# Two edge sorts of a graph kernel: ranks by matrix products, one-hots by edge column, runs of 32 scattered inside the sorts

## Chip, cores and metric

One core of a Trainium2 chip. The metric is the device time of one execution in microseconds (us), the median of the runs. The profiled execution is one of the same kernel with the hardware profiler on; its time is the span of its trace.

## What is computed

Two graph layers over 6250 nodes with 256 features and 106250 directed edges (src, dst, a type from 0 to 15). The first is graph attention with two heads of 128, summed by src; the second sums messages by dst, with one weight matrix for each of 16 relations:

```python
h = relu(layernorm(x)); Wh = (h @ W_w + W_b).reshape(N, 2, 128)
e = leaky_relu(s[src] + t[dst])            # s, t: Wh with a_src, a_dst
alpha = exp(e - segment_max(e, src)[src]) / denom[src]
x = x + segment_sum(alpha * Wh[dst], src)
h = relu(layernorm(x)); h_all = einsum('nd,rdo->rno', h, W_r)
deg = maximum(count of edges by (type, dst), 1)
x = x + segment_sum(h_all[type, src] / deg[type, dst], dst) + h @ W0_w.T + W0_b
```

Edges come sorted by dst, not by src. The kernel sorts them itself, on the chip, on every execution.

## The kernel before, in words

Nodes lie in 49 tiles of 128. An edge belongs, for the first layer, to the tile of its src, for the second to that of its dst. Both layers work through groups of 512 slots that belong to one tile only; the sorts bring every edge's number into a slot. The program is a row of blocks; a block begins when all engines have left the one before.

**Sorts** (lines 220 to 530). Edges lie as 125 partitions by 850 columns. Sort 0 (by src tile) and sort 1 (by dst tile) each go through 17 chunks of 50 columns. For a chunk, VectorE writes a one-hot of 49 tiles by 50 columns (`hot_tiles`, L408), scans it into ranks inside the partition (`rank_edges`, L413), and copies the totals out (`total_tiles`, L418). TensorE multiplies the totals by two triangular or full matrices (`count`, L512, L513). VectorE rounds each tile's run up to granules of 8 (GRAN) and accumulates their starts (L424 to L447). GpSimd adds the starts to the ranks (`add_bases`, L276) and masks them by the one-hot (`mask_ranks`, L281), 2450 elements a partition each, and VectorE sums over tiles (`rank_sum`, L451): now each edge has its place in the chunk. Places are split into row and column (L455 to L467), VectorE writes one-hots of 128 rows (`hot_rows`, L475) and of 56 columns (`hot_columns`, L483) for all 50 edge columns at once, GpSimd multiplies the column one-hots by the two halves of the edge's number (`put_values`, L289), TensorE sums 50 products of row one-hot and valued column one-hot in PSUM (`compaction`, L522), and ScalarE moves the result out (`move_packed`, L321). The stages of a chunk are pipelined over chunks by hand: `repeat` runs a list of (lag, stage) pairs on each engine, and an engine runs its list in that order. LayerNorm, transposes and projections of the 49 node tiles run beside on TensorE and ScalarE, and SP stores the projected table.

**Destinations and scatter** (lines 530 to 660). VectorE accumulates granules over chunks, finds for each granule of each chunk the row of the records table in DRAM it goes to (L614 to L659, among them a sum over tiles at L658), and the tile of every group, which goes through DRAM and back. Then 238 indirect transfers on GpSimd's queue (`scatter`, L575; 7 for each of 34 chunks) write granules of 8 numbers, 128 to a transfer; ScalarE fills two staging buffers (L588, L589).

**Records** (lines 660 to 730). SP loads the table back (L686), TensorE transposes it (L697) and VectorE unpacks the numbers into node row, place in the tile and relation.

**GAT pass** (L732 to L935): 268 groups; four gathers of 128 rows a group by GpSimd (L774), one-hots, scores, maxima from PSUM (L896), exponentials on ScalarE and sums on TensorE. **Between the layers** (L940 to L1160): residual (L1029), second LayerNorm, the products with the 17 weight matrices (L1148), degrees counted group by group (L1158 on TensorE, L1012 on GpSimd). **Last stage** (L1162 to L1300): 268 groups, four gathers each (L1193); per gather one one-hot of 128, scaled by a per-partition number (L1278), and sums on TensorE (L1241) and VectorE (L1288).

The number of groups is fixed when the program is built, from the padding that granules may need: 268.

Two lines that the prediction uses as prices:

```python
last = v.tensor_scalar(W1[k.slot(2)][:, c, :], iota[:, :], slot_loc[:, bass.ds(k.v, 1), c],
                       wt[k.slot(2)][:, c:c + 1], ALU.is_equal, ALU.mult)          # L1278
last = v.scalar_tensor_tensor(x, acc[...], rden[:, t, h], x, ALU.mult, ALU.add)    # L1029
```

Of the kernel before, what the change touches and what calls it, by code (L numbers as in the profile page):

```python
# [34 lines left out]
ALLC = SORTS * CHUNKS  # L35
GRAN = 8
GCOLS = -(-(EPART * CCOL + TILES * (GRAN - 1)) // (P * GRAN))
HI = GCOLS * GRAN
SUB = 4
GROUP = SUB * P  # L40
GPG = GROUP // GRAN
UNROLL = 4
MAXGRAN = (EDGES + CHUNKS * TILES * (GRAN - 1)) // GRAN
GROUPS = (MAXGRAN + TILES * (GPG - 1)) // GPG
GROUPS = -(-GROUPS // UNROLL) * UNROLL
REGION = GROUPS * GPG + CHUNKS * GCOLS * P
PADLOC = 1000.0
BIG = float(2.0 ** 100)
LOW = 12
CENTER = (P * NODES * RELS >> LOW) // 2  # L50

# [44 lines left out]
def build(nc, A, out):  # L96
    ctx = ExitStack()
    with ctx:
# [3 lines left out]
        def sem(name):  # L102
            return ctx.enter_context(nc.semaphore(name))
# [4 lines left out]
        records = nc.dram_tensor("records", [SORTS * REGION, GRAN], F32, kind="Internal").ap()  # L108
        gtile_dram = nc.dram_tensor("gtile_dram", [SORTS, 3 * P], I32, kind="Internal").ap()
# [7 lines left out]
        gtile = sb("gtile", [1, SORTS, GROUPS], I32)  # L117
# [38 lines left out]
        tile_hot = [carve([TILES, CCOL], BF16) for _ in range(2)]  # L156
        rank = [carve([TILES, CCOL]) for _ in range(2)]
        lo_hot = [carve([CCOL, P], F16)]
        hi_hot = [carve([CCOL, HI], F16) for _ in range(2)]
        hi_val = [carve([CCOL, 2, HI], F16)]  # L160
        scan_keep = carve([TILES, CCOL], BF16)
        edge_tile = carve([SORTS, ECOL])
        edge_val = carve([SORTS, ECOL])
        edge_low = carve([SORTS, ECOL])
        hi_val.append(Carve(carve.at)([CCOL, 2, HI], F16))
        edge_i = carve([3, ECOL], I32)
        ints = carve([2, ECOL], I32)
        zero = carve([512])
        abc = carve([2 * HD])
        w_in = carve([2, DIM])  # L170
        prod = carve([HD])
# [11 lines left out]
        below = sbe("below", [P, P], BF16)  # L183
        allone = sbe("allone", [P, P], BF16)
        iota_i = sbe("iota_i", [P, P], I32)
        totals = [sbe(f"totals{i}", [P, TILES], BF16) for i in range(2)]
        gran_i = [sbe(f"gran_i{i}", [P, 2, TILES], I32) for i in range(2)]
        gran_f = [sbe(f"gran_f{i}", [P, 2, TILES]) for i in range(2)]
        pos_f = [sbe(f"pos_f{i}", [P, CCOL]) for i in range(2)]
        pos_i = [sbe(f"pos_i{i}", [P, 4, CCOL], I32) for i in range(2)]  # L190
        gran_n = sbe("gran_n", [P, TILES, ALLC])
        gran_at = sbe("gran_at", [P, ALLC, TILES + 1])
        packed = sbe("packed", [P, ALLC, 2, HI], F16)
        one_row = sbe("one_row", [P, TILES])


        with ExitStack() as ps:
            pT = [psum(ps, f"pT{i}", [P, 2, P]) for i in range(2)]
            pP = [psum(ps, f"pP{i}", [P, 512]) for i in range(2)]
            pB = [psum(ps, f"pB{i}", [P, 512]) for i in range(2)]  # L200
            pC = [psum(ps, f"pC{i}", [P, 512]) for i in range(2)]
            edges_in, weights_in, x_in, zeroed = sem("edges_in"), sem("weights_in"), sem("x_in"), sem("zeroed")
            pool_c, consts, dve_c = sem("pool_c"), sem("consts"), sem("dve_c")
# [6 lines left out]
            (tile_hots, ranks, totals_ready, counted, padded, in_granules, tile_ends, tile_starts, bases, based, masked_ranks,  # L210
# [3 lines left out]
            SPLIT = 2 * CHUNKS - 1  # L214
            assert SPLIT + CHUNKS - 1 == TILES

            def tiles_beside(stages):
                def run(k):
                    second = k.least >= CHUNKS
                    j = k.least - second * CHUNKS  # L220
# [1096 lines left out]
```

## Time and profile before

| | us |
|---|---|
| median of 3 runs (lowest, highest) | 5576.41 (5574.42, 5579.16) |
| span of the profiled execution | 5574.8 |
| start to the first pipelined chunk | 66.05 |
| sorts, pipelined part | 1273.25 |
| destinations | 48.80 |
| scatter | 315.70 |
| records | 23.90 |
| GAT pass | 1454.30 |
| between the layers | 914.40 |
| last stage and store | 1478.40 |
| TensorE, VectorE, ScalarE, GpSimd busy | 3660.4, 3603.6, 1260.8, 3585.5 |

How to read the rows: PE is TensorE's matrix products and PEld its weight loads, DVE is VectorE, ACT ScalarE, POOL GpSimd, SP the engine that issues most plain transfers. PEclk is the granted clock of TensorE as a share of full speed. A group of instructions is given as line, engine, operation, what it writes and reads with partitions by elements, count, then busy us and mean ns of one, then the idle time just before them. Busy times of one engine can overlap by a little, since an instruction's duration counts from its start to the end of its writes while the next one has begun; the distance from start to start is then less than the duration. In a timeline, successive instructions of a line are one row: start, time until the last one ends, and how many. The share of a stage is what counts, since each stage has another limit.

### The profile page before, as it was taken

What the parts mean: (1) busy time and instruction counts of PE and PEld (TensorE: products, weight loads), DVE (VectorE), ACT (ScalarE), POOL (GpSimd) and SP (SyncE); (2) the same over time, 40 slices, a digit from 0 to 9 for tenths busy, and PEclk for the clock granted to TensorE, in tenths of its full rate; (3) what the DMA queues carried; (4) which work ended last, traced back from release to release, by engine and by line L of the source; (5) the groups of instructions that cost most, each with busy time, mean ns of one, the idle gap of its engine ahead of it and who ended that gap; (6) DMA issues with size and microseconds to landing.
All of it is one profiled execution on the core that took longest, in us unless ns stands there. A gap on an engine that the chain in (4) does not pass through costs nothing. (4 is left out here: it accounts for less than half of the span.)

```text
span 5574.8 us, 84897 instructions
## 1 busy us (share of the span) xinstructions
PE 3660.4 (66%) x22372; PEld 2944.3 (53%) x22373; DVE 3603.6 (65%) x7503; ACT 1260.8 (23%) x4081; POOL 3585.5 (64%) x2801
## 2 busy tenths in 40 slices
PE   1332222221005999999999749999987777777875
PEld 1222211111005999999999724444456666666664
DVE  8999999999005877878787574444444444444442
ACT  0000000000002655656555301111111111111110
POOL 3878877875775777777777302222257777777774
PEclk9555555555556999999999769999987877777776
DMA  2000000000002333333346722323333333333357
GB/s 71 8 7 7 4 6 4 3 4 1 3 3 68 101 102 102 102 101 102 102 102 93 94 89 121 135 124 132 129 112 99 99 99 99 100 99 100 99 92 110
DMA packets 151553, 422.00 MB, mean 76 GB/s; under 512 B 45384, under 2 KB 75168, under 8 KB 145223
## 3 DMA queue, kind: packets, MB, share of 16 engines
q0 software_dynamic: 110528, 284.34, 22.2%
q1 hardware_dynamic: 40966, 136.94, 6.4%
q8 instruction: 29, 0.48, 0.0%
q14 instruction: 30, 0.24, 0.0%
HBM read 303.36 MB, written 117.76 MB: 76 GB/s over the span
## 5 line engine op out<-in xcount | busy, mean ns | idle before, releaser
L774 POOL DMA_INDIRECT arena<-wh_table,idx_ring x1072 | 1075.8, 1004 | 368.2 <-issue 304.1
L1193 POOL DMA_INDIRECT arena<-rel_table,idx_ring x1072 | 1089.1, 1016 | 333.7 <-issue 313.2
L1241 PE MATMUL rA<-arena 128*128 128x256 f32 x2144 | 776.0, 525 | 325.2 <-issue 177.7
L1241 PEld LDWEIGHTS rA<-arena 128*128 128x128 f32 x2144 | 535.7, 262 | 440.2 <-issue 259.5
L1148 PE MATMUL qH<-arena,hT 128*128 128x512 f32 x1568 | 687.9, 596 | 0.0
L792 ACT ACTIVATE arena<-arena,expo 128x128 f32<-128x128 bf16 x2144 | 652.3, 390 | 6.8 <-DVE expo L919 6.8
L1012 POOL TENSOR_TENSOR inv_deg<-inv_deg,arena 128x16 f32 x268 | 176.2, 657 | 726.6 <-ACT arena L1115 577.9
L289 POOL TENSOR_TENSOR arena<-arena 128x2800 f16<-128x2800 f16 x68 | 546.8, 8060 | 120.0 <-DVE arena L483 120.0
L1288 DVE TENSOR_TENSOR X<-X,rA 128x256 f32 x268 | 112.8, 421 | 784.4 <-PE rA L1241 783.0
L852 PE MATMUL pA<-arena 128*128 128x129 f32 x4288 | 608.1, 301 | 0.9 <-ACT arena L792 0.9
L852 PEld LDWEIGHTS pA<-arena 128*128 128x128 f32 x4288 | 561.7, 211 | 1.1 <-ACT arena L792 1.1
L1148 PEld LDWEIGHTS qH<-arena,hT 128*128 128x128 f32 x1568 | 292.7, 189 | 371.2 <-issue 371.2
L522 PE MATMUL pC<-arena 128*128 128x112 f16 x1700 | 155.4, 289 | 505.9 <-POOL arena L289 505.9
L1209 ACT ACTIVATE arena<-rX 128x512 f32<-128x512 bf16 x268 | 160.0, 597 | 1249.3 <-PE rX L1220 1249.2
L276 POOL TENSOR_TENSOR arena<-arena,gran_f 128x2450 f32<-128x2450 f32 x34 | 302.3, 8890 | 205.7 <-DVE gran_f L447 205.7
L522 PEld LDWEIGHTS pC<-arena 128*128 128x128 f16 x1700 | 148.8, 143 | 528.7 <-issue 296.6
L896 DVE TENSOR_REDUCE tile_max<-pX 128x1 f32<-128x512 f32 x536 | 344.7, 684 | 107.5 <-PE pX L841 106.8
L1075 DVE COPY arena<-qH 128x512 f32<-128x512 f32 x196 | 135.2, 690 | 395.5 <-PE qH L1148 395.4
L889 DVE SCALAR_TENSOR_TENSOR arena<-arena,e_rec 128x512 f32<-128x512 bf16 x536 | 346.2, 688 | 0.3 <-issue 0.3
L512 PE MATMUL pB<-totals,below 128*128 128x49 bf16 x34 | 7.5, 220 | 496.4 <-DVE totals L418 496.4
L825 PE MATMUL pS<-SM,arena 128*128 x2144 | 293.7, 259 | 52.5 <-DVE z L876 39.8
L1230 PE MATMUL rE<-inv_deg,arena 128*128 x2144 | 319.9, 283 | 3.5 <-issue 1.2
(208 smaller groups left out, 6701.9 us busy)
## 6 DMA issues: line engine op xcount, KB each, us to landing
rel_table<-arena SPq DMA_DIRECT2D x49, 2048.0 KB, 6.3
arena<-wh_table,idx_ring POOLq DMA_INDIRECT x1072
arena<-rel_table,idx_ring POOLq DMA_INDIRECT x1072
wh_table<-proj SPq DMA_DIRECT2D x49, 130.0 KB, 1.9
arena<-wh_table SPq DMA_DIRECT2D x49, 130.0 KB, 2.1
X<-in_x SPq DMA_DIRECT2D x1, 6144.0 KB
out<-X SPq DMA_DIRECT2D x1, 6144.0 KB
arena<-in_L_gnn_W_r SPq DMA_DIRECT2D x2, 2048.0 KB
```

The source lines that it names most:

```text
L276: g.tensor_tensor(rank[sl], rank[sl], gran_f[sl][:, 0, :, None].to_broadcast([P, TILES, CCOL]), ALU.add).then_inc(based, 1)
L289: last = g.tensor_tensor(hi_val[k.slot(2)][:, :, i, :], hi_hot[k.slot(2)], part[:, :, None].to_broadcast([P, CCOL, HI]), ALU.mult)
L522: last = pe.matmul(pC[k.slot(2)][:, 0:2 * HI], lo_hot[0][:, t, :], hi_val[k.slot(2)][:, t, :, :].rearrange("p f h -> p (f h)"), start=(t = ...
L774: g.indirect_dma_start(G[sl][:, c, :], None, wh_table, bass.IndirectOffsetOnAxis(ap=idx_ring[sl][:, c:c + 1], axis=0)).then_inc(got[sl], 16)
L792: last = act.activation(weight[k.slot(2)][:, h, c, :], other[k.slot(RING)][:, c, :], ACT.Exp, bias=expo[k.slot(2)][:, c, h:h + 1], scale=-BIG)
L852: last = pe.matmul(pA[sl][:, h * HW:(h + 1) * HW], weight[sl][:, h, c, :], G[k.slot(RING)][:, c, h * HW:(h + 1) * HW], start=(c == 0), sto ...
L889: v.scalar_tensor_tensor(masked[k.slot(2)][:, h, :, :], other[k.slot(RING)], -BIG, e_rec[k.slot(MRING)][:, :, h:h + 1].to_broadcast([P, SU ...
L896: v.tensor_reduce(tile_max[k.slot(2)][:, h:h + 1], pX[h][:, :, :].rearrange("p c e -> p (c e)"), AX.X, ALU.max).then_inc(reduced, 1)
L1148: last = pe.matmul(pH[j % 4][:, :], h[:, i, :], wr[:, i, j * 512:(j + 1) * 512], start=(i == 0), stop=(i == 1))
L1193: g.indirect_dma_start(G1[sl][:, c, :], None, rel_table, bass.IndirectOffsetOnAxis(ap=idx_ring[sl][:, c:c + 1], axis=0)).then_inc(got1[sl] ...
L1230: last = pe.matmul(qE[sl][:, c * RELS:(c + 1) * RELS], OT1[sl][:, c, :], inv_deg[:, bass.ds(b, 1), :].rearrange("p t r -> p (t r)"), start ...
L1241: last = pe.matmul(qA[sl][:, 0:DIM], W1[sl][:, c, :], G1[k.slot(RING)][:, c, :], start=(c == 0), stop=(c == SUB - 1))
```

## The change

Granules become runs of 32 (GRAN), a chunk needs 2 transfers of 128 runs (GCOLS) and its compacted matrix is 128 by 64 (HI); the number of groups is now worked out from runs that lie element by element behind one another, 260, and the degree stage counts 270 (GPAD), the last ten empty.

The tile one-hot is written for a whole sort at once, one instruction for each of 49 tiles over 850 columns in bfloat16 (`hot_tiles`). TensorE counts each edge column's tiles with one matmul of one column (`count`, 850 for a sort). A scan over the 850 counts, `run_sizes`, `run_starts`, `offsets` and `run_jumps` give every tile's and chunk's start; the starts are written as two bfloat16 rows into partitions 125 and 126 of the tile one-hot by two transfers on SP (`base_to_hot`). The rank is then one matmul per batch of 10 columns (`rank`), whose weights are triangular with a large number on the diagonal, so that the maximum over the 49 tiles (`pick`, from PSUM) is the place of the edge's own tile plus that number.

One-hots are written per edge column, with the place as a per-partition scalar: 128 float16 elements for the row (`lo_hot`), and twice 64 for the column, multiplied in the same instruction by a half of the edge's number (`hi_val`). These 3 x 1700 instructions are written out one by one, with no loop in the program, as are the matmuls of `compaction`; the buffers hold two batches. GpSimd keeps only constants and the scatters, which are issued inside the sorts, 2 for a chunk, each chunk after the one before has landed, to rows of one element (a run of 32 is written from its first element on, and the padding at its end is written over by the run that follows). Projections go beside the batches of sort 0, and so do the counts and starts of sort 1. The block of destinations and scatter goes, and with it the tiles' way through DRAM. Unpacking for sort 1 has one more operation.

```diff
-GRAN = 8
+GRAN = 32
 HI = GCOLS * GRAN
+BATCH = 10
+BATCHES = ECOL // BATCH
+PER = CCOL // BATCH
-GROUPS = (MAXGRAN + TILES * (GPG - 1)) // GPG
+GROUPS = (EDGES + TILES * (GRAN - 1 + GROUP - 1)) // GROUP
...
-        records = nc.dram_tensor("records", [SORTS * REGION, GRAN], F32, kind="Internal").ap()
+        records = nc.dram_tensor("records", [SORTS * REGION, 1], F32, kind="Internal").ap()
...
+                    def base_to_hot(s):
+                        sp.wait_ge(base_rows, s + 1)
+                        sp.dma_start(hot[EPART:EPART + 1, :, :], base_hi[0:TILES, :, :].rearrange("b k t -> b (k t)")).then_inc(base_in, 16)
+                        sp.dma_start(hot[EPART + 1:EPART + 2, :, :], base_lo[0:TILES, :, :].rearrange("b k t -> b (k t)")).then_inc(base_in, 16)
...
+                    def scatter(s, k):
+                        n = s * CHUNKS + k
+                        g.wait_ge(dests_read, n + 1)
+                        g.wait_ge(staged, n + 1)
+                        if n:
+                            g.wait_ge(scattered, 16 * GCOLS * n)
+                        g.nop(nofuse=True)
+                        for j in range(GCOLS):
+                            g.indirect_dma_start(records, bass.IndirectOffsetOnAxis(ap=dest_i[:, n, j:j + 1], axis=0),
+                                                 stage[n % STAGES][:, j, :], None).then_inc(scattered, 16)
...
+                    def hot_tiles(s):
+                        if s:
+                            v.wait_ge(ranked, s * BATCHES)
+                        for b in range(TILES):
+                            last = v.tensor_scalar(hot[E, b, :], edge_tile[E, s, :], float(b), None, ALU.is_equal)
+                        last.then_inc(hot_done, 1)
...
+                    def pick(s, n):
+                        v.wait_ge(ranked, s * BATCHES + n + 1)
+                        v.tensor_reduce(pos_f[E, n * BATCH:(n + 1) * BATCH], pR[n % 2][E, 0:BATCH * TILES].rearrange("p (t b) -> p t b", b=TILES),
+                                        AX.X, ALU.max).then_inc(picked, 1)
...
+                    def one_hots(s, n):
+                        m = s * BATCHES + n
+                        r = m % RB
+                        if m >= RB:
+                            v.wait_ge(compacted, m - RB + 1)
+                        for j in range(BATCH):
+                            t = n * BATCH + j
+                            v.tensor_scalar(lo_hot[r][E, j, :], iotah[E, :], row_pos[E, t:t + 1], None, ALU.is_equal)
+                            for f in range(2):
+                                last = v.tensor_scalar(hi_val[r][E, j, f, :], iotah[E, 0:HI], col_pos[E, t:t + 1], edge_val[s][f][E, t:t + 1],
+                                                       ALU.is_equal, ALU.mult)
+                        last.then_inc(one_hots_done, 1)
...
+                    def count(s, t):
+                        return pe.matmul(pK[0:TILES, t:t + 1], hot[E, :, t], one_col[E, 0:1], start=True, stop=True)
...
+                            if m >= 2:
+                                pe.wait_ge(picked, m - 1)
+                            pe.matmul(pR[n % 2][E, 0:BATCH * TILES], lower[0:EPART + 2, 0:EPART],
+                                      hot[0:EPART + 2, :, n * BATCH:(n + 1) * BATCH].rearrange("p b t -> p t b"), start=True, stop=True).then_inc(ranked, 1)
...
+                    def compaction(s, n):
+                        m = s * BATCHES + n
+                        k = s * CHUNKS + n // PER
+                        if n % PER == 0 and k >= 2:
+                            pe.wait_ge(staged, k - 1)
+                        pe.wait_ge(one_hots_done, m + 1)
+                        for j in range(BATCH):
+                            last = pe.matmul(pC[k % 2][:, 0:2 * HI], lo_hot[m % RB][E, j, :], hi_val[m % RB][E, j, :, :].rearrange("p f h -> p (f h)"),
+                                             start=(n % PER == 0 and j == 0), stop=(n % PER == PER - 1 and j == BATCH - 1))
+                        last.then_inc(compacted, 1)
```

The order on VectorE is: 49 tile one-hots of sort 0, preparation, sizes, offsets; then for each sort 85 `pick`, positions, (after sort 0's, the 49 tile one-hots of sort 1,) and 85 batches of `one_hots` with `past_runs`, `read_dests` and `numbers` once in a chunk.

## Rows read from the trace of the kernel before

**Rows 1.** Busy time by stage, whole span, first line naming the columns
```profile
core 0: us, PE busy (x) PEld busy (x) DVE busy (x) ACT busy (x) POOL busy (x), PEclk, DMA share, GB/s
66.05:1339.30 1273.25, 336.41 (x2160) 250.25 (x2160) 1249.23 (x681) 72.53 (x230) 1003.25 (x136) 0.57 0.02 5
1339.30:1388.10 48.80, 0.00 (x0) 0.00 (x0) 47.30 (x41) 0.57 (x4) 1.26 (x4) 0.53 0.01 0
1388.10:1703.80 315.70, 0.00 (x0) 0.00 (x0) 18.04 (x4) 10.75 (x64) 237.86 (x238) 0.50 0.03 3
1703.80:1727.70 23.90, 5.26 (x24) 4.26 (x24) 14.94 (x20) 0.00 (x0) 0.00 (x0) 0.50 0.14 46
1727.70:3182.00 1454.30, 1386.86 (x11770) 1367.54 (x11771) 1136.46 (x3481) 832.11 (x2944) 1075.78 (x1072) 0.91 0.44 98
3182.00:4096.40 914.40, 806.66 (x3060) 385.15 (x3058) 427.98 (x698) 161.15 (x302) 176.95 (x269) 0.94 0.31 125
4096.40:5574.80 1478.40, 1125.22 (x5360) 937.04 (x5360) 659.42 (x2412) 182.02 (x536) 1089.07 (x1072) 0.76 0.41 99
```

**Rows 2.** Who waited for whom in the sorts: total us, times, longest
```profile
POOL arena L276 <- DVE gran_f L447: 205.7, 34, 76.6
...
DVE pos_f L451 <- POOL arena L281: 8.0, 2, 4.0
```

**Rows 3.** Groups of instructions by line
```profile
L413 DVE TENSOR_TENSOR_SCAN arena<-arena 128x2450 f32<-128x2450 bf16 x34 | 178.6, 5254 | 0.1
L451 DVE TENSOR_REDUCE pos_f<-arena 128x50 f32<-128x2450 f32 x34 | 158.2, 4654 | 8.0 <-POOL arena L281 8.0
L522 PE MATMUL pC<-arena 128*128 128x112 f16 x1700 | 155.4, 289 | 505.9 <-POOL arena L289 505.9
L418 DVE CAST totals<-arena 128x49 bf16<-128x49 f32 x34 | 144.5, 4249 | 0.1
L658 DVE TENSOR_REDUCE arena<-arena 128x119 f32<-128x5950 f32 x2 | 12.7, 6352 | 0.1
```

**Rows 4.** Timeline of the first chunks, VectorE and GpSimd: start, us, instruction
```profile
74.08 0.21 DVE L418 CAST totals<-arena 128x49 bf16<-128x49 f32 x1
...
83.88 4.10 DVE L418 CAST totals<-arena 128x49 bf16<-128x49 f32 x1
...
78.76 9.16 POOL L276 TENSOR_TENSOR arena<-arena,gran_f 128x2450 f32<-128x2450 f32 x1 [76.56 <-DVE gran_f L447]
```

**Rows 5.** Timeline of VectorE, tensor_scalar with constants: 50 and 850 elements
```profile
110.05 0.18 DVE L461 TENSOR_SCALAR pos_i<-pos_i 128x50 int32<-128x50 int32 x1
110.15 0.17 DVE L462 TENSOR_SCALAR pos_i<-pos_i 128x50 int32<-128x50 int32 x1
...
18.36 0.60 DVE L372 TENSOR_SCALAR arena<-arena 125x850 int32<-125x850 int32 x1 [6.63 <-DMA arena<-in_edge_type]
18.88 0.60 DVE L373 TENSOR_SCALAR arena<-arena 125x850 int32<-125x850 int32 x1
```

**Rows 6.** L1278: four in a row in the timeline, and the line's instructions
```profile
5493.46 1.11 DVE L1278 TENSOR_SCALAR arena<-iota,slot_loc,arena 128x128 f32<-128x128 f32 x4
...
L1278 DVE TENSOR_SCALAR arena<-iota,slot_loc,arena x1072: 327/341/575, 4101.2 to 5540.7; 128x128 f32<-128x128 f32 x179
```

**Rows 7.** Timeline of VectorE, two of L1029, and the group
```profile
3209.36 0.62 DVE L1029 SCALAR_TENSOR_TENSOR X<-arena,X  x2
...
L1029 DVE SCALAR_TENSOR_TENSOR X<-arena,X (+1 forms) x98 | 29.7, 345 | 1.4
```

**Rows 8.** Timeline of TensorE, runs of short matmuls
```profile
4053.46 0.75 PE L1158 MATMUL pD<-arena 128*128 128x16 bf16 x24
...
1333.88 4.85 PE L522 MATMUL pC<-arena 128*128 128x112 f16 x50 [15.13 <-POOL arena L289]
```

**Rows 9.** Transfers by issue: count, KB each, us to landing
```profile
wh_table<-proj SPq DMA_DIRECT2D x49, 130.0 KB, 1.9
```

**Rows 10.** Maxima from PSUM: two in the timeline, and the group
```profile
3136.21 1.28 DVE L896 TENSOR_REDUCE tile_max<-pX 128x1 f32<-128x512 f32 x2
...
L896 DVE TENSOR_REDUCE tile_max<-pX 128x1 f32<-128x512 f32 x536 | 344.7, 684 | 107.5 <-PE pX L841 106.8
```

More of the change, by code:

```diff
@@ L155, in build @@
         carve = Carve()
[L156 to L171, printed above, removed]
+        hot = carve([TILES, ECOL], BF16)
+        edge_tile = carve([SORTS, ECOL], BF16)
+        edge_val = [[carve([ECOL]) for _ in range(2)] for _ in range(SORTS)]
+        one_row = carve([ECOL], BF16)
         early = ctx.enter_context(ExitStack())
@@ new lines, in build @@
+        before = scratch[:, 0:ECOL + 1]
+        base = scratch[:, ECOL + 2:2 * ECOL + 2].rearrange("p (k t) -> p k t", t=CCOL)
+        base_hl = scratch[:, 2 * ECOL + 2:3 * ECOL + 2].bitcast(BF16).rearrange("p (n k t) -> p n k t", n=2, t=CCOL)
+        base_hi, base_lo = base_hl[:, 0, :, :], base_hl[:, 1, :, :]
+        RB = 2
+        shared = carve.at
+        lo_hot = [carve([BATCH, P], F16) for _ in range(RB)]
+        hi_val = [carve([BATCH, 2, HI], F16) for _ in range(RB)]
+        past = [carve([GCOLS, P]) for _ in range(2)]
@@ new lines, in build @@
+        STAGES = 4
+        low = [carve([HI]) for _ in range(2)]
+        stage = [carve([GCOLS, GRAN]) for _ in range(STAGES)]
+        carve = Carve(shared)
+        zero = carve([GROUP])
+        abc = carve([2 * HD])
+        w_in = carve([2, DIM])
+        prod = carve([HD])
+        lower = sbe("lower", [P, EPART + 1], BF16)
+        lower_f = carve([EPART + 1])
+        sooner = sbe("sooner", [P, TB])
+        step = sbe("step", [P, TB])
+        one_col = sbe("one_col", [P, 2], BF16)
+        one_colf = sbe("one_colf", [P, 2])
@@ L292, in _ @@
+                    g.wait_ge(zeroed, 16 * SORTS * -(-GROUPS // P))
                     for s in range(SORTS):
-                        repeat(g, CHUNKS, 2, [(3, put_values), (1, add_bases), (1, mask_ranks)], start=s * CHUNKS)
+                        for k in range(CHUNKS):
+                            scatter(s, k)
+                    g.wait_ge(scattered, 16 * GCOLS * SORTS * CHUNKS)
                 @block.scalar
@@ L524, in _ @@
-                    for s in range(SORTS):
-                        repeat(pe, CHUNKS, 2, [(3, compaction), (0, count), (0, tiles_beside([(0, transpose_h), (1, project)]))],
-                               start=s * CHUNKS)
-        carve = Carve()
-        number = carve([ALLC, HI])
-        part = [carve([ALLC, HI]) for _ in range(2)]
-        after = carve([TILES, ALLC])
-        keep_c = carve([TILES, ALLC])
-        shift = carve([ALLC, TILES + 1])
-        delta = carve([ALLC, TILES + 1])
@@ new lines, in destinations @@
+                    def destinations(s, k):
+                        m = s * CHUNKS + k
+                        pe.wait_ge(steps, m + 1)
+                        if m:
+                            pe.wait_ge(dests_read, m)
+                        for j in range(GCOLS):
+                            last = pe.matmul(dest_ps[:, m * GCOLS + j:m * GCOLS + j + 1], past[m % 2][B, j, :], one_colf[B, 0:1], start=True, stop=True)
+                        last.then_inc(dests, 1)
+                    def compaction(s, n):
+                        m = s * BATCHES + n
+                        k = s * CHUNKS + n // PER
[6 more added lines that the diff above has]
+                        last.then_inc(compacted, 1)
```

650 lines of the change are left out of this document (303 added, 347 removed).

## The prediction, made before the changed kernel was built or run

> **What bounds the kernel now.** I read the span by stage first [rows 1]: the reader should see the bound change hands. In the sorts (66 to 1339 us) VectorE is busy 1249.23 of 1273.25 us, the rest beside it. Then come destinations on VectorE (48.80 us), a scatter whose 238 transfers GpSimd issues (315.70 us, VectorE at 18), and the reload of the records (23.90). These four make 1661.65 us ahead of the GAT pass at 1727.7, and each waits for the one before. After it the GAT pass is TensorE's, with GpSimd's gathers close behind, and the last stage is the gathers'. Then the waits in the sorts [rows 2]: VectorE's longest wait for GpSimd is 8.0 us in all, GpSimd waits 205.7 for VectorE. That makes VectorE the bound, but not all its time is its own [rows 3, 4]: the 49-element copy of L418 takes 0.21 us where GpSimd is idle and 4249 ns on the mean; the 4.10 us one at 83.88 lies inside a GpSimd product that runs from 78.76 for 9.16 us. So both engines hold each other up in some operations, and GpSimd's element work costs VectorE time though it is off the path.
>
> **The change, part by part.** The scatter stage, the destinations and the granule arithmetic go. What VectorE gets is 5100 one-hot instructions (per edge column one of 128 float16 elements with one per-partition scalar, and two of 64 with two), 98 of 850 bfloat16 elements, 170 maxima over 490 PSUM elements, and small ones. The sum below follows VectorE to the start of the GAT pass.
>
> *Price of a one-hot.* No row has this instruction. Two rows without per-partition scalars give start-to-start times [rows 5]: 0.10 us for 50 elements (110.05 to 110.15) and 0.52 for 850 (18.36 to 18.88), so 74 ns and 0.525 ns an element at 32 bits. L1278 is the nearest of all: the same operation with two scalars, 128 float32 elements, and four starts in 1.11 us whose last takes 0.341: (1.11 - 0.341)/3 = 256 ns [rows 6]. The line gives 74 + 67 = 141; the remaining 115 I give to two scalars, 58 each. L1029 has one scalar and two tensors: 0.62 - 0.345 = 0.275 us apart [rows 7], which at one element per 1.05 ns (74 + 134) leaves 67 for its scalar, so about the same size. For float16 I take half the element time of 32 bits (my choice, bounded next): wide 74 + 58 + 34 = 166, narrow 74 + 115 + 17 = 206, a column 166 + 2 x 206 = 578 ns. Ends: no element time at all, 132 + 2 x 189 = 510; 32-bit pace, 199 + 2 x 223 = 645. Middle: 1700 x 0.578 = 983 us, between 867 and 1097. A rule in the Trainium skill, VectorE: DVE Perf Modes, section on the TRN2 errata, asks for tiles of 512 elements or more since a fixed cost is paid per instruction, and prices a tile at 58 plus elements over the mode's factor, in cycles of 0.96 GHz. By it (an estimate) the columns would take 1700 x 0.248 = 422 us; for L1278 it gives 127 ns, where the row shows 256.
>
> *Prep and counts.* The first edges are there at 18.36 [rows 5]. Two conversions and 49 tile one-hots of 850: at half the element time 74 + 223 = 297 ns, 14.6 us (ends: 49 x 0.09 = 4, and 49 x 0.52 = 25), so done at about 34. Then TensorE counts with 850 matmuls of one column: one each 31 ns for 16 columns where the granted clock is 0.94, 97 for 112 in the sorts, at 0.57 [rows 1, 8]. I take 64, 54 us, to 88; ends 61 and 117. VectorE meanwhile does what it did up to 66.05, plus 14.6, less some six edge operations: about 75, so it waits 13. Sizes, a scan of 850 (at L413's 2.1 ns an element, 1.8 us [rows 3]), some 20 small operations, two trips to TensorE and the base rows' two transfers on SP (a 130 KB store lands in 1.9 us [rows 9]): 17. **Ranking starts at 105** (91 to 133).
>
> *Ranking.* TensorE's 490 columns at the 112-column pace of [rows 8] take 0.43 us; the maximum over 512 PSUM elements takes 0.684 us and two in a row end in 1.28, so 0.60 apart [rows 10]. Two buffers, so VectorE sets it: 85 x 0.62 = 53 us a sort, 106 in both. Positions: six operations of 850, about 5 each, 10. The second sort's tile one-hots 14.6.
>
> *Beside the one-hots.* Per chunk a threshold of 256 elements, a read of destinations and a join of two PSUM halves, about 0.7: 24 for 34 chunks. Handing batches over (170 semaphores, a two-deep ring) 16; sizes of sort 1 inside sort 0, 8.
>
> *What hides.* TensorE in sort 0 has per batch of ten columns ten compaction matmuls, 1.1 us at 97 ns for 112 columns [rows 8] (128 here), 20 counts for half of the batches, 1.3, and the projections: 336.41 of the stage [rows 1] less L522's 155.4 [rows 3] and a little is 170, 2.0 a batch. That is 4.5 against VectorE's 5.8; it stays hidden, but with no more than 1.3 us to spare. The scatters cost nothing: two a chunk, each at 1.3 us issue pitch (315.70 us for 238 [rows 1]), and a chunk lasts 29 us, so that even the new wait for the chunk before has landed is over in time; behind it on GpSimd are only later scatters. VectorE's wait for the stage buffers is four chunks old. ScalarE has 10 us of copies moved.
>
> *Tail.* Last compaction, two copies, two scatters and their landing, 9; then the records as now, 24, and a stage change of 1.5.
>
> Sum: 105 + 106 + 10 + 14.6 + 983 + 24 + 16 + 8 + 9 + 24 + 1.5 = 1301 for 1727.7: **-427**. Of 268 groups 8 go, at 1454.30/268 = 5.43 us in the GAT pass and about the same in the last stage [rows 1]: -43 and -43. The degree stage counts 270 groups for 268 on GpSimd, which is busy 177 of 914 us there [rows 1]: nothing; without that cover two groups cost 1.3. Unpacking gains two small operations, in the 24. Together 5574.8 - 513 = 5062. The span of the profiled execution stands 1.6 us below the median of 5576.41: **5063 us**. With the bounds of columns (867 to 1097) and ranking start, 4930 to 5205.
>
> **The rivals.**
> *A: the fast element mode isn't used, and each one-hot costs L1278's 256 ns.* For it: L1278 is the nearest row, and its spacing may be a floor of two-scalar instructions rather than a sum. Against: L1029 with one scalar and one element a beat takes no more. 5100 x 0.256 = 1306, +323: 5386.
> *B: scalars are cheaper.* If the 115 ns of L1278 are partly a slower element pace (134 for 128 elements leaves 24 a scalar), a scalar costs 24 to 29 and float16 keeps its pace: wide 74 + 24 + 34 = 132, narrow 74 + 48 + 17 = 139, a column 0.41, 697 us, -286. TensorE's 4.5 per batch then ends last in sort 0, which gives some 35 back: about 4810.
> *B2: a fixed 58 cycles and nothing for scalars*, as if L1278's extra time came from the GpSimd transfers beside it (its longest is 575 against a median of 341 [rows 6]). Columns 0.25 us, sort 1 then 211 for 492, sort 0 held by TensorE at 4.5 x 85 = 383 for 492: -390, 4670. Against: the 256 ns spacing stands in a regular run of four. It is what the Trainium skill's rule named above gives.
> *C: TensorE's strided operand is slow.* Ranks read 490 columns 1700 bytes apart. On VectorE a stride costs: L451 takes 4654 ns for 2450 elements, 1.90 each, L658 6352 for 5950, 1.07, in order [rows 3]. If TensorE reads at half pace, 0.82 a batch for 0.62, +34; at a quarter, 1.64, +173: 5097 to 5236. The same would slow the counts. The Trainium skill's Advanced Engine Details and Errata, section Memory Cachelines, has lines of 16 bytes in SBUF and a penalty where each access meets another line; no row here shows TensorE at such a stride.
> *D, on the slower side: one-hots don't overlap.* L1278's own duration is 341 ns [rows 6]; that starts come closer rests on nothing being held between them. If each is finished before the next begins (a semaphore or a scalar read that must wait), 5100 x 0.341 = 1739, +756: 5819. It turns to slower from 983 + 513 = 1496 us, 293 ns an instruction. Against: the run of four overlaps and shares its shape with the new code.
> That the change doesn't do what it says is excluded by the diff: the scatter stage is gone from it.
>
> **How the numbers follow.** Forecast 0.58, A 0.10, B 0.14, B2 0.04, C 0.10, D 0.04. The range 4800 to 5330 takes in the forecast, B and C whole, and leaves out A, B2 and D: 0.18. Faster 0.95, since only D ends on the other side; slower 0.04; within 0.2% (11 us, about what a measurement of this kernel can tell) 0.01. Since nearly all the chance lies on one side, the sign is the firm part and the price of a column the loose one: a tenth of a microsecond in it is 170 us.
>
> **What would show it right or wrong.** In the changed kernel's profile: ranking from about 105 us, picks 0.62 apart, one-hots at a mean pitch of 0.19 us (10 columns in 5.8), VectorE over 95% busy to about 1270, GpSimd idle but for 68 scatters, the gathers of the GAT pass from about 1301, and 1040 of them. One-hots of both kinds at 0.256 speak for A, a pitch under 0.15 for B, TensorE ending last in sort 0 for B or B2, picks that wait for TensorE for C, a pitch of 0.34 for D. The prediction fails if sorting and records together take under 1050 us or over 1570, or if groups in the later stages no longer cost 5.43.

## The result, and the profile after

The changed kernel takes 5129.76 us (median of 4 runs, 5127.39 to 5131.60), the kernel before 5576.60 in the same runs: a ratio of 0.92, 95% interval 0.9187 to 0.9213. The forecast was 5063 with a range of 4800 to 5330, so the sign and the range held, and the time came out 67 us above the forecast. The profiled execution has a span of 5128.0 us.

By stage (each of the last lines cut at the same places of the program as [rows 1]; columns as there):

```profile
18.70:33.00 14.30, 0.00 (x0) 0.00 (x0) 14.29 (x50) 0.00 (x0) 0.00 (x0) 1.00 0.80 255
33.00:72.40 39.40, 39.30 (x328) 39.30 (x328) 38.15 (x155) 0.34 (x1) 0.00 (x0) 1.00 0.11 41
72.40:135.50 63.10, 62.90 (x524) 62.81 (x524) 0.02 (x1) 1.09 (x2) 0.00 (x0) 1.00 0.00 1
135.50:151.30 15.80, 1.00 (x5) 0.56 (x6) 7.22 (x17) 0.00 (x0) 0.00 (x0) 1.00 0.11 11
151.30:235.00 83.70, 79.67 (x85) 15.22 (x85) 60.03 (x91) 0.00 (x0) 0.00 (x0) 1.00 0.00 0
235.00:250.20 15.20, 0.00 (x0) 0.00 (x0) 15.17 (x52) 0.00 (x0) 0.00 (x0) 1.00 0.00 1
250.20:758.40 508.20, 368.75 (x2165) 290.59 (x2165) 504.25 (x2617) 65.84 (x208) 31.87 (x32) 0.61 0.05 15
758.40:842.60 84.20, 79.64 (x86) 15.19 (x85) 60.81 (x92) 0.57 (x3) 1.92 (x2) 0.50 0.01 2
842.60:1340.10 497.50, 120.49 (x908) 98.48 (x908) 497.46 (x2601) 3.57 (x16) 31.97 (x32) 0.50 0.01 2
1340.10:1377.20 37.10, 6.49 (x34) 5.25 (x34) 16.10 (x26) 0.22 (x1) 1.91 (x2) 0.50 0.10 30
1377.20:2780.40 1403.20, 1328.88 (x11418) 1308.81 (x11419) 1103.66 (x3377) 807.19 (x2856) 1047.03 (x1040) 0.92 0.43 99
2780.40:3698.90 918.50, 807.73 (x3068) 385.57 (x3066) 429.84 (x698) 161.15 (x302) 179.79 (x271) 0.94 0.31 124
3698.90:5128.00 1429.10, 1093.55 (x5200) 910.96 (x5200) 640.21 (x2340) 176.62 (x520) 1059.76 (x1040) 0.76 0.41 100
```

The GAT pass begins at 1377.2 where it began at 1727.7: 350.5 us gained, 427 forecast. The three later stages changed by 1403.20 - 1454.30 = -51.1, 918.50 - 914.40 = +4.1 and 1429.10 - 1478.40 = -49.3, where -43, 0 and -43 were forecast. So the whole miss lies ahead of the GAT pass, and 10 us of it come back behind.

Two stretches stand out. From 72.4 to 135.5 VectorE does nothing (0.02 us) and TensorE counts; and in the two ranking stretches it is VectorE that is not full (60 of 84 us), TensorE that is (79.67 of 83.70). In both one-hot stretches VectorE is full, as foreseen, and GpSimd does nothing but its scatters.

The timeline of the changed kernel at those places (start, us, engine, line, operation, in brackets the idle time ahead and what ended it):

```profile
33.10 102.20 PE L578 MATMUL pK<-one_col,arena 125*49 125x1 bf16 x850 [33.10 <-DVE arena L417]
...
135.54 0.77 DVE L474 MEMSET scratch<- 50x851 f32 x1 [63.12 <-PE pK L578]
...
143.08 0.89 SPq L273 DMA_DIRECT2D arena<-scratch  x1
144.01 0.72 SPq L274 DMA_DIRECT2D arena<-scratch  x1
151.33 1.95 PE L598 MATMUL pRank<-arena,lower 127*125 127x490 bf16 x2 [10.21 <-DMA arena<-scratch]
...
200.15 0.67 DVE L501 TENSOR_REDUCE edge_i<-pRank 125x10 f32<-125x490 f32 x1 [0.20 <-PE pRank L598]
201.14 0.67 DVE L501 TENSOR_REDUCE edge_i<-pRank 125x10 f32<-125x490 f32 x1 [0.33 <-PE pRank L598]
202.01 0.67 DVE L501 TENSOR_REDUCE edge_i<-pRank 125x10 f32<-125x490 f32 x1 [0.20 <-PE pRank L598]
...
250.93 0.49 DVE L522 TENSOR_SCALAR arena<-iotah,edge_i,arena 125x64 f16<-125x64 f16 x2
251.34 0.24 DVE L520 TENSOR_SCALAR arena<-iotah,edge_i 125x128 f16<-125x128 f16 x1
251.51 0.49 DVE L522 TENSOR_SCALAR arena<-iotah,edge_i,arena 125x64 f16<-125x64 f16 x2
251.92 0.24 DVE L520 TENSOR_SCALAR arena<-iotah,edge_i 125x128 f16<-125x128 f16 x1
```

850 counts take 102.2 us, 120 ns each, and VectorE waits 63.12 us for the last. Picks come 0.87 and 1.00 us apart in turn, 0.935 on the mean, each after a wait for TensorE. The columns repeat every 0.58 us.

Against the sum of the prediction, in us:

| term | forecast | measured | from |
|---|---|---|---|
| ranking starts | 105 | 151.3 | timeline |
| ranking, both sorts | 106 | 160.8 | 151.3 to 231.7, 758.4 to 838.8 |
| positions | 10 | 7.7 | to 235.6 and 842.6 |
| tile one-hots of sort 1 | 14.6 | 14.6 | 235.6 to 250.2 |
| columns, work per chunk, handover, sizes | 1031 | 1005.7 | 508.2 + 497.5 |
| tail, records, stage change | 34.5 | 37.1 | 1340.1 to 1377.2 |
| sum | 1301 | 1377.2 | |

### The profile page after: what moved, and what is told of

Its sections match the earlier page's. It is cut to its first block and busy times, and to the rows that moved or that the text cites. A ratio compares the mean times of both kernels' runs of the same rounds, so it can differ in the third digit from the quotient of the medians.

```text
span 5128.0 us, 90405 instructions
## 1 busy us (share of the span) xinstructions
PE 3988.4 (78%) x23816; PEld 3132.8 (61%) x23817; DVE 3391.1 (66%) x12124; ACT 1217.9 (24%) x3909; POOL 2357.0 (46%) x2437
## 5 line engine op out<-in xcount | busy, mean ns | idle before, releaser
L790 POOL DMA_INDIRECT arena<-wh_table,idx_ring x1040 | 1047.0, 1007 | 356.2 <-issue 293.9
L1205 POOL DMA_INDIRECT arena<-rel_table,idx_ring x1040 | 1059.8, 1019 | 323.5 <-issue 304.6
L1253 PE MATMUL rA<-arena 128*128 128x256 f32 x2080 | 754.2, 526 | 306.2 <-issue 162.2
L522 DVE TENSOR_SCALAR arena<-iotah,edge_i,arena 125x64 f16<-125x64 f16 x3400 | 869.1, 306 | 0.0
L322 POOL DMA_INDIRECT records<-arena,dest_i x68 | 67.7, 995 | 1273.4 <-DVE arena L544 1235.7
L634 PE MATMUL pC<-arena 125*128 125x128 f16 x1700 | 204.7, 304 | 515.9 <-DVE arena L522 515.7
L868 PE MATMUL pA<-arena 128*128 128x129 f32 x4160 | 578.3, 297 | 0.9 <-ACT arena L808 0.9
L868 PEld LDWEIGHTS pA<-arena 128*128 128x128 f32 x4160 | 534.4, 208 | 1.1 <-ACT arena L808 1.1
L634 PEld LDWEIGHTS pC<-arena 125*128 125x128 f16 x1700 | 161.4, 139 | 550.7 <-DVE arena L522 469.3
L520 DVE TENSOR_SCALAR arena<-iotah,edge_i 125x128 f16<-125x128 f16 x1700 | 437.9, 258 | 0.0
```

Source lines behind the costliest of these rows:

```text
L520: v.tensor_scalar(lo_hot[r][E, j, :], iotah[E, :], row_pos[E, t:t + 1], None, ALU.is_equal)
L522: last = v.tensor_scalar(hi_val[r][E, j, f, :], iotah[E, 0:HI], col_pos[E, t:t + 1], edge_val[s][f][E, t:t + 1], ALU.is_equal, ALU.mult)
L634: last = pe.matmul(pC[k % 2][:, 0:2 * HI], lo_hot[m % RB][E, j, :], hi_val[m % RB][E, j, :, :].rearrange("p f h -> p (f h)"), start=(n % P ...
L790: g.indirect_dma_start(G[sl][:, c, :], None, wh_table, bass.IndirectOffsetOnAxis(ap=idx_ring[sl][:, c:c + 1], axis=0)).then_inc(got[sl], 16)
L868: last = pe.matmul(pA[sl][:, h * HW:(h + 1) * HW], weight[sl][:, h, c, :], G[k.slot(RING)][:, c, h * HW:(h + 1) * HW], start=(c == 0), sto ...
L1205: g.indirect_dma_start(G1[sl][:, c, :], None, rel_table, bass.IndirectOffsetOnAxis(ap=idx_ring[sl][:, c:c + 1], axis=0)).then_inc(got1[sl] ...
```

## Experiments

The theory after the result: the one-hots cost what was forecast; the two missed terms, counts and ranks, have one cause, that TensorE reads operands with 1700 bytes between elements slowly. The rival: a count has a fixed price whatever it reads, and the ranks wait for the handover between their two PSUM buffers. Unless a range stands beside it, a time below is of one execution, and is compared with the changed kernel's 5129.8; the kernel before, run beside them, took between 5573.66 and 5577.42. Only the last version was run several times, and the kernel before took 5577.50 to 5588.89 beside it.

### The disputed matmuls by themselves

In the idle time of TensorE in sort 1, into PSUM that nothing reads:

```diff
+    if n in (20, 22, 24, 26): 20 x pe.matmul(pK[0:TILES, c:c + 1], hot[E, :, c - 850], one_col[E, 0:1], ...)
+    if n in (30, 32, 34, 36): 20 x pe.matmul(pK[0:TILES, c:c + 1], flat[E, (c - 930) * TILES:(c - 929) * TILES], one_col[E, 0:1], ...)
+    if n in (40, 42, 44): 4 x pe.matmul(pP[E, 0:490], lower, [hot[..., k] as "p t b", flat[..., 490 * i:490 * (i + 1)], hot[..., k]], ...)
```

> The changed kernel with 172 extra matmuls beside the one-hots of sort 1, where TensorE idles some 4.8 us per batch; their results are used nowhere. In batches 20 to 26: 80 counts as they are (49 weights 1700 bytes apart). In 30 to 36: 80 with 49 weights in a row. In 40: 4 of 490 columns read as the ranks are, in 42: 4 with the 490 in a row, in 44: 4 that read runs of 10 columns. Stride theory: the first kind stays at 120 ns apart and the second falls to 30 to 65; the rank form keeps about 0.9 us, the form in a row takes 0.41 (490 columns at 1.2 GHz), runs of 10 lie near 0.5. Rival (a fixed cost of a count, and a rank that only waits for its buffer): both kinds of count are 120 ns apart, and the three wide forms all take the same. The time stays within 5 us of the changed kernel's 5130.

5125.79 us. The timeline of TensorE, one row of each kind:

```profile
968.35 2.56 PE L644 MATMUL pK<-one_col,arena 125*49 125x1 bf16 x20
...
1026.91 1.03 PE L648 MATMUL pK<-one_col,arena 125*49 125x1 bf16 x20
...
1085.37 3.67 PE L653 MATMUL pProj<-arena,lower 127*125 127x490 bf16 x4
1096.88 1.84 PE L653 MATMUL pProj<-arena,lower 127*125 127x490 bf16 x4
1108.54 1.84 PE L653 MATMUL pProj<-arena,lower 127*125 127x490 bf16 x4
```

Start to start (a row's time less the last one's 0.258, 0.182, 1.05 and 0.616, over 19 or 3): a strided count 121 ns, one with its 49 weights in a row 45; 490 columns read with the stride 0.874 us, in a row 0.408, and in runs of ten columns 0.408 as well. The rival falls for the counts. For the ranks 0.874 of the 0.935 is TensorE's own reading. The granted clock does not set it: it was 1.00 in the first ranking stretch and 0.50 in the second, and both took 80.4 us.

### Counts without the stride

```diff
-    return pe.matmul(pK[0:TILES, t:t + 1], hot[E, :, t], one_col[E, 0:1], start=True, stop=True)
+    b, c = i // 2, slice(0, 512) if i % 2 == 0 else slice(512, ECOL)
+    return pe.matmul(pK[0:TILES, c], strip[E, TILES - 1 - b:2 * TILES - 1 - b], hot[E, b, c], start=(b == 0), stop=(b == TILES - 1))
```

> The counts of all edge columns by 98 matmuls a sort in place of 850: for each tile a matrix of zeros with one column of ones as weights, the tile's one-hot row as moving operand, 512 and 338 columns in a row, summed in PSUM. Same values. Theory (the 850 strided counts hold the start of the ranking from 72 to 135 us): the counts end before the layernorm statistics at 72, the ranking starts at about 89 in place of 151, and the time falls by 60 to 65 to about 5067; beside sort 0 nothing changes, since VectorE sets it. Rival (the preparation of sizes waits for something else, such as the zeroing of the records or the base rows): less than 20 us fall away.

5065.02 us, 65 less. In its timeline the 98 matmuls end at 53.6, long before VectorE is ready, and the ranking starts at 88.78:

```profile
33.57 20.02 PE L582 MATMUL pK<-arena,strip 125*49 125x512 bf16 x98 [33.57 <-DVE arena L420]
...
73.00 0.77 DVE L477 MEMSET scratch<- 50x851 f32 x1
...
88.78 3.89 PE L602 MATMUL pRank<-arena,lower 127*125 127x490 bf16 x4 [10.21 <-DMA arena<-scratch]
```

Nothing else held the sizes: the memset that had waited 63 us waits for nothing.

### Ranks in runs of ten columns

```diff
-    hot[0:EPART + 2, :, n * BATCH:(n + 1) * BATCH].rearrange("p b t -> p t b")
+    hot[0:EPART + 2, :, n * BATCH:(n + 1) * BATCH]
-    pR[n % 2][E, 0:BATCH * TILES].rearrange("p (t b) -> p t b", b=TILES)
+    pR[n % 2][E, 0:BATCH * TILES].rearrange("p (b t) -> p t b", t=BATCH)
```

> The rank's moving operand read tile by tile, 10 columns in a row of one tile and then the next, and the maxima read PSUM with a stride of 40 bytes in place of 4. Same values. Stride theory: the matmul falls from 1.05 to 1.1 us to some 0.6, so that a pick comes every 0.67 in place of 0.935: 170 x 0.265 = 45 us, if the strided PSUM read costs VectorE nothing; if that read costs it 1.8 times as much, as the strided SBUF read of L451 did, a pick takes 1.2 us and the time rises by 45. Rival (the handover between two buffers sets it): no change within 10 us.

5096.31 us, 33 less of the 45 expected. The timeline:

```profile
201.10 1.25 DVE L501 TENSOR_REDUCE edge_i<-pRank 125x10 f32<-125x490 f32 x2 [0.18 <-PE pRank L598]
...
202.53 1.24 DVE L501 TENSOR_REDUCE edge_i<-pRank 125x10 f32<-125x490 f32 x2 [0.19 <-PE pRank L598]
```

Two picks every 1.43 us, 0.715 each; the pick's own duration did not grow by the strided read of PSUM (mean 664 ns for 668). What is left of the wait is the turn taking of two buffers, so the rival had a part in it. The time fell by less than 170 x 0.22 = 37 us, but the first gather of the GAT pass came 35.4 us earlier (1342.9 for 1378.3).

### Ranks with four buffers

```diff
+    pA = pR + pC
-    if m >= 2:
-        pe.wait_ge(picked, m - 1)
+    if n >= 4:
+        pe.wait_ge(picked, m - 3)
```

> Four PSUM buffers for the ranks in place of two (the two of the compaction are free then); all else as it is. Stride theory (TensorE needs 0.85 to 0.9 us for each 490 columns, so it is itself the bound): picks come every 0.88 in place of 0.935, 3 to 10 us off. Rival (matmul and pick take turns on two buffers, 1.1 + 0.67 + 0.1 for two): with four buffers picks come every 0.67, 170 x 0.265 = 45 us off, 5085.

5113.34 us, 16 less; picks come every 0.87 us, the probe's 0.874:

```profile
200.18 0.67 DVE L502 TENSOR_REDUCE edge_i<-pC 125x10 f32<-125x490 f32 x1 [0.20 <-PE pC L600]
201.05 0.67 DVE L502 TENSOR_REDUCE edge_i<-pC 125x10 f32<-125x490 f32 x1 [0.20 <-PE pC L600]
201.92 0.67 DVE L502 TENSOR_REDUCE edge_i<-pRank 125x10 f32<-125x490 f32 x1 [0.20 <-PE pRank L600]
```

With buffers enough, TensorE's strided reading is the bound, and beside it the handover was worth only 0.06 of the 0.935. The two causes do not simply add up: the stride alone gave 0.22 and the buffers alone 0.06, but both removed at once give 0.36. The last version below has both, and its picks come two every 1.15 us:

```profile
90.57 1.23 DVE L507 TENSOR_REDUCE edge_i<-pC 125x10 f32<-125x490 f32 x2
91.72 1.23 DVE L507 TENSOR_REDUCE edge_i<-pRank 125x10 f32<-125x490 f32 x2
```

The time with four buffers alone fell by 5 us more than 170 x 0.065. In its trace the GAT pass gains 7.8 us (first gather at 1370.5 for 1378.3); the other 8.5 us lie behind, in stages whose code is the same. These took 5.4 us less in the run with the extra matmuls too, so nothing speaks for a gain by the buffers there.

### Is the price of a one-hot made as the sum says?

A column came out at 0.58 for 0.578. Whether the parts are right or only the sum, two kernels tell. First, 32-bit input:

```diff
-    v.tensor_scalar(lo_hot[r][E, j, :], iotah[E, :], row_pos[E, t:t + 1], None, ALU.is_equal)
+    v.tensor_scalar(lo_hot[r][E, j, :], iota[E, :], row_pos[E, t:t + 1], None, ALU.is_equal)
```

(and the same for the two narrow ones.)

> The one-hots read the row of numbers 0 to 127 in float32 in place of float16; they still write float16. Theory (a 16-bit one-hot runs at twice the element pace of a 32-bit one): 128 elements cost 33 ns more, 64 cost 17, a column 67, 1700 columns 114 us: 5244. Rival (the element pace is the same for both, and the sum came out right by chance): within 15 us of 5130. A third way, the whole mode is lost with mixed types (1.05 ns an element): 128 elements cost 100 more, 64 cost 50, a column 200, 340 us more.

5242.54 us, 113 more of the 114 expected. Second, one more instruction per column:

```diff
+    if s == 0: v.tensor_scalar(spare[r][E, j, :], iotah[E, 0:HI], 5.0, None, ALU.is_equal)
+    else: v.tensor_scalar(spare[r][E, j, :], iotah[E, 0:HI], col_pos[E, t:t + 1], None, ALU.is_equal)
```

> One more one-hot of 64 float16 elements per edge column, written to a buffer that nothing reads: in sort 0 with a constant in place of a per-partition scalar, in sort 1 with one per-partition scalar. Theory (74 ns, plus 58 per scalar, plus 0.26 per element): 91 ns in sort 0 (77 us), 149 in sort 1 (127 us), together 5334. Rival (a fixed price near 150 to 160 for any such instruction, scalars nearly free): 130 us in each sort, 5390, and no difference between the sorts.

5327.52 us, 198 more of the 204 expected. The timeline, sort 0 and sort 1:

```profile
299.99 0.16 DVE L523 TENSOR_SCALAR spare<-iotah 125x64 f16<-125x64 f16 x1
300.08 0.49 DVE L527 TENSOR_SCALAR arena<-iotah,edge_i,arena 125x64 f16<-125x64 f16 x2
...
1100.56 0.22 DVE L525 TENSOR_SCALAR spare<-iotah,edge_i 125x64 f16<-125x64 f16 x1
1100.70 0.49 DVE L527 TENSOR_SCALAR arena<-iotah,edge_i,arena 125x64 f16<-125x64 f16 x2
```

0.09 us with a constant, 0.14 with a scalar (forecast 0.091 and 0.149). The three parts stand: a fixed 74 ns, some 55 for each per-partition scalar, 0.26 ns for a 16-bit and 0.52 for a 32-bit element.

### 268 groups again

```diff
-GROUPS = -(-GROUPS // UNROLL) * UNROLL
+GROUPS = -(-GROUPS // UNROLL) * UNROLL + 8
```

> 268 groups of 512 slots as before, in place of 260; the eight more are empty. Theory (each group costs its gathers' pitch): 8 x 5.4 us in the GAT pass and 8 x 5.4 in the last stage, 87 together, so 5217; the rest of what the two stages gained, 51 + 49 - 87 = 13 us, stays. Rival (these stages gained by something else): less than 40 us come back.

5236.09 us, 106 more where 87 were expected and 13 were to stay: all of the gain of the later stages is the groups', and one costs 106/16 = 6.6 us, not 5.43. The eight are the last and empty. In the GAT pass GpSimd's gathers, 1.25 us apart within a group, stand 3 to 5 us apart between several of the last groups. In the last stage they keep their pace (42.1 us for the last eight groups), but the work behind them lags: from the last gather to the end 64.2 us pass, 52.7 in the changed kernel. Why was not tried.

### One-hots of ten columns at once

With the price of an instruction known, the opposite of the change's choice is the cheaper one on paper: the broadcast comparisons of the kernel before, on ten columns.

```diff
-    for j in range(BATCH): ...
+    v.tensor_tensor(hi_hot[r][E, :, :], iotah[E, None, 0:HI].to_broadcast(narrow), col_pos[E, c, None].to_broadcast(narrow), ALU.is_equal)
+    v.tensor_tensor(lo_hot[r][E, :, :], iotah[E, None, :].to_broadcast(wide), row_pos[E, c, None].to_broadcast(wide), ALU.is_equal)
+    for f in range(2):
+        v.tensor_tensor(hi_val[r][E, :, f, :], hi_hot[r][E, :, :], edge_val[s][f][E, c, None].to_broadcast(narrow), ALU.mult)
```

> The one-hots of ten columns at once by tensor-tensor comparison with both operands broadcast, as the kernel before did for 50: one of 640 elements, one of 1280, and two products of 640 with the halves of the numbers, 4 instructions for 30. By L475 and L483 of before (1.13 and 1.19 ns an element) a batch takes 0.76 + 1.45 + 1.5 = 3.7 us on VectorE in place of 5.74. In sort 1 that is 85 x 2.0 = 173 us off; in sort 0 TensorE, busy 368.75 us there now, becomes the bound at some 4.4 a batch: 115 off. Together near 4840. Rival (16-bit operands with broadcasts run slower than those rows, 1.8 ns an element or more): 5.8 us a batch and no gain.

4861.42 us, 268 less. VectorE takes 3.6 us a batch (0.74 + 1.40 + 1.47), for 3.7 expected, but there is a new wait. The scatters' line in the changed kernel and then here, and the timeline in sort 1:

```profile
L322 POOL DMA_INDIRECT records<-arena,dest_i x68: 952/990/1233, 297.8 to 1343.9; - x68
L324 POOL DMA_INDIRECT records<-arena,dest_i x68: 952/1006/74200, 283.1 to 1076.8; - x68
```

```profile
905.99 46.35 POOL L324 DMA_INDIRECT records<-arena,dest_i  x1 [1.98 <-DMA records<-arena,dest_i]
948.56 1.47 DVE L524 TENSOR_TENSOR arena<-iotah,edge_i 125x1280 f16<-125x1280 f16 x1
949.96 1.54 DVE L527 TENSOR_TENSOR arena<-hi_hot,arena 125x640 f16<-125x640 f16 x2
...
954.84 0.23 DVE L548 SCALAR_TENSOR_TENSOR arena<-pC,arena 128x64 f32<-128x64 f32 x1 [3.35 <-DMA records<-arena,dest_i]
...
955.58 1.05 POOL L324 DMA_INDIRECT records<-arena,dest_i  x1 [1.99 <-DVE arena L548]
...
961.95 1.17 POOL L324 DMA_INDIRECT records<-arena,dest_i  x1 [0.30 <-issue]
965.09 46.35 POOL L324 DMA_INDIRECT records<-arena,dest_i  x1 [1.97 <-DMA records<-arena,dest_i]
```

A scatter that took 0.99 us beside the change's one-hots takes up to 74.2. It ends when VectorE at last stops, after 951.5, because its staging buffers are full. But not every transfer beside the row waits: VectorE runs on from 954.84 without a pause, and the four scatters from 955.58 to 961.95 take 1.05 to 1.64 us before the fifth takes 46.35 again. In the tail the missed scatters follow, some 26 us between VectorE's last one-hot and the reload at 1085.0. The tail, from that one-hot to the first gather, is 52.7 us for 38.2 in the changed kernel, and in sort 1 VectorE waits 17.1 us for scatters at the staging buffers: together more than the 22 by which the time lies above 4840. Sort 0's one-hots took 389.0 us for 504.7, the 115 off that were expected.

### The four together, and who holds GpSimd

Counts by tile, ranks in runs, four buffers, ten columns at once:

> Counts by 98 matmuls, ranks in runs of 10 columns, four rank buffers and one-hots of ten columns at once, all four together. Theory (each removes its own term): from 4861 with batched one-hots alone, 63 for the counts, 170 x (0.935 - 0.58) = 60 for the ranks, and some 60 in sort 0, where TensorE without the 850 counts needs no more than VectorE's 3.65 us a batch: about 4680. Rival (GpSimd, whose scatters took up to 74 us each beside the batched one-hots, becomes the bound and holds VectorE at the staging buffers): above 4740.

4684.62 us, as added up: by the trace the counts gave 64 us, the ranks 60 and sort 0 57. The longest scatter is again 74.2, and VectorE waits 26.4 us for scatters at the staging buffers, so the rival's mechanism is there, at a smaller price than it named. Then the same with the two comparisons reading float32 (`iota` for `iotah`):

> The same four, with the comparisons reading float32 numbers in place of float16. Theory (VectorE's unbroken 16-bit work keeps GpSimd from writing its transfers): two of four instructions per batch no longer hold it, the scatters fall back to 1 to 3 us and the time to 20 to 30 below the version with float16, unless the element pace suffers. Rival (any unbroken VectorE work does it): scatters of 40 us and more stay.

4677.31 us, and a scatter of 74.2 stays: that the 16-bit comparisons hold GpSimd off falls, though the products were left in float16. (Times of one execution that differ by 10 us are not told apart here; the last version's own runs spread by that much.) Then with the wide one-hot per column as in the change:

```diff
-    v.tensor_tensor(lo_hot[r][E, :, :], iotah[E, None, :].to_broadcast(wide), row_pos[E, c, None].to_broadcast(wide), ALU.is_equal)
+    for j in range(BATCH):
+        t = n * BATCH + j
+        v.tensor_scalar(lo_hot[r][E, j, :], iotah[E, :], row_pos[E, t:t + 1], None, ALU.is_equal)
```

> The same four, but the 128-wide one-hots per edge column as in the change (1.63 us a batch in place of 1.40), the rest batched. Theory as before (per-column instructions leave GpSimd room, its longest scatter was 1.2 us beside them): scatters back near 1 us, VectorE 170 x 0.23 = 39 us more, the tail some 25 less: within 20 us of the version with all four. Rival (the products alone hold GpSimd): scatters stay long and the time is 39 above.

4679.45 us. The scatters' line with all four, and then with the wide one-hots per column:

```profile
L326 POOL DMA_INDIRECT records<-arena,dest_i x68: 954/1096/74209, 187.6 to 896.7; - x68
```

```profile
L326 POOL DMA_INDIRECT records<-arena,dest_i x68: 952/990/3609, 188.8 to 896.9; - x68
```

Ten short instructions in a batch let GpSimd through (at most 3.6 us). What VectorE pays for them, the staging buffers (no wait for a scatter, 26.4 us with all four) and the tail (38.1 us for 52.6) give back. So the long waits come only where VectorE runs tensor-tensor instructions without a break; in sort 0 with batched one-hots alone, while VectorE still paused for TensorE, the scatters had taken 0.96 us. What it is in them that holds a transfer is not shown: they are also long (0.7 to 1.4 us for 0.16 to 0.2) and read two tensors, no run separates the three, and some transfers pass beside them. The Trainium skill (Advanced Engine Details and Errata, VectorE Performance Modes) has the second SBUF port of VectorE shared with GpSimd, for instructions in a two-port mode. The trace agrees that one engine holds the other off. It differs in that the section's table gives tensor-tensor instructions no two-port mode, and beside them GpSimd waits up to 74.2 us, while the per-column one-hots, at 0.26 ns an element, let it through in 1.2. The same kernel in several runs:

> The version with counts by tile, ranks in runs, four rank buffers, and batched narrow one-hots beside 128-wide ones per column, timed against the kernel before: 4680 us, a ratio of 0.839, and against the changed kernel's 5129.76 some 450 us less. Rival (the single look was lucky, as the scatters' order beside VectorE can differ from run to run): over 4700.

4688.56 us (4684.13 to 4694.51, 4 runs), a ratio to the kernel before of 0.84 (95% interval 0.8386 to 0.8414): a version that beats both. It lies 441 us below the changed kernel's 5129.76, though the two were not run side by side and the kernel before took 10 us longer beside this one (5586.68 for 5576.60). The rival's 4700 is not reached.

## Why the prediction was right, and where it was wrong

The sign and the bound were right, and so was the price on which the forecast was loosest. That the time came out only 67 us off is in part luck: counts and ranks cost 101 us more than forecast, and work beside the one-hots and the later stages took 25 and 10 us less.

**The bound and the price of a column: right.** VectorE sets the one-hot stretches (497.46 of 497.50 us busy), and the column price put together from L461, L372, L1278 and L1029 ([rows 5, 6, 7]) held in its sum and in each part. Float16 at half the 32-bit element time, marked as a choice, is what the float32 run shows. Rivals A, B and D are out with it. So is B2: by the rule of the Trainium skill (VectorE: DVE Perf Modes, the TRN2 errata) a column was estimated at 0.248 us, and the trace shows 0.58.

**Counts: wrong, +46 us.** The step "I take 64, 54 us, to 88" failed. Both rows behind it [rows 8] read weights that lie in a row; these lie 1700 bytes apart, and cost 121 ns, where 45 are paid in a row. The stride was named for the ranks and left out of the sum for the counts, though rival C said that it would slow them too. The first stretch is worse placed than it looked: VectorE waits 63 us there, not 13, because it has nothing to do before the sizes.

**Ranks: wrong, +55 us.** "TensorE's 490 columns at the 112-column pace of [rows 8] take 0.43 us" is the pace of columns in a row (0.408 measured); with the stride it is 0.874, and the two buffers add 0.06. So VectorE did not set the picks. "Two buffers, so VectorE sets it" was wrong by itself as well: with runs of ten and two buffers a pick still takes 0.715, and 0.575 only with four. This is rival C at about half pace, with the time inside its 5097 to 5236, and at 0.10 it had too small a chance: what spoke for it was a measured stride, of VectorE's in [rows 3], and nothing spoke against it. The Trainium skill (Advanced Engine Details and Errata, Memory Cachelines) has a penalty in SBUF where each access meets another line of 16 bytes. The runs agree: 0.874 us with 1700 bytes between elements, 0.408 with ten bfloat16 elements, 20 bytes, in a row.

**What hides: right, with the margin smaller than forecast in one place.** TensorE in sort 0 is busy 368.75/85 = 4.3 us a batch (4.5 forecast, the counts dearer and the rest cheaper) and did not hold VectorE. The mean hides the half with the counts: from 250.2 to 505.0 TensorE is busy 237.34 of 254.80 us, about 5.4 of VectorE's 5.8 a batch, and afterwards 131.41 of 253.40. The scatters cost nothing: 1 us each, and the wait for the one before never showed on VectorE. The handover of batches, the chunk work and the sizes together cost 23 us of the 48 allowed; no one-hot waited for the two-deep ring.

**Groups: right in kind, short by 14 us.** The mean of a group, 5.43, was used for eight that are empty and last; they cost 6.6. The mean itself stayed (1403.20/260 = 5.40). The degree stage's two more groups do not show: the stage took 4 us longer as cut above, but from the last gather of the GAT pass to the first of the last stage it is 951.8 us for 952.5 before, and between 945.8 and 954.4 in the other runs with 260 groups.

## What to carry to other kernels

A matmul's price is taken from a row that reads its operands as the new one will: the number of columns alone hid a factor of 2.1 here for moving operands and 2.7 for weights. Reading runs of ten elements brought the moving operand back to the full pace, though the picks needed four buffers as well; for the counts it was making the one-hot the moving operand, in a row, that did it. The price of a VectorE instruction on few elements can be put together from two or three start-to-start distances in a trace, and tells when a broadcast over ten columns beats thirty short instructions. Before VectorE is packed without gaps, look who else is to work beside it: here a transfer of GpSimd, beside tensor-tensor instructions without a break, could stand until the row ended.

## What the runs showed of the hardware that was not expected

- The granted clock stood at 1.00 all through the strided counts and the first ranks, and at 0.50 in the second ranks; the time of a strided rank was the same, 80.4 us for 85.
- Beside tensor-tensor instructions in an unbroken row an indirect transfer of GpSimd took some 46.3 us three times in one run and 74.2 at most, while others took 1.05 to 1.64; beside tensor-scalar instructions of 0.16 to 0.2 us, just as unbroken, 1.2 us at most (1.5 in the run with one more of them for each column, 6.2 once where they read float32).
- The two transfers of base rows on SP, issued at 143.08 and 144.01, released TensorE at 151.33, 7.3 us after the second's issue began, where a 130 KB store landed in 1.9 [rows 9]. They move 81.3 KB each and write one partition.
